# A message-passing kernel: finishing each group ahead of the next group's sums, and turning the last group run by run

## What was changed

The halves of a batch (512 nodes) are finished at once: low part and own row accumulate into the first 64 rows of the bank that holds the other parts, so one 512-column matmul does the first layer, and one copy takes it out. A group's two batches are both finished ahead of the next group's first sums; the one-hot of the second is written inside the sort of the first class. In the last group the sums are split in three runs (classes 0 to 2, 3, and 4 to 5), and each run is turned when it is split, into one PSUM bank for each of the four half batches; the second batch's one-hot goes into the buffer of the sign tiles. For that group DVE does mask and residual in one operation from PSUM, and each half is stored by itself. SP issues reloads and stores. A scratch tile is shared, and the bias row is loaded four times and not twice.

```diff
+    CUTS = {g: (2, 5) for g in range(len(GROUPS))}
+    CUTS[len(GROUPS) - 1] = (2, 3, 5)
     chunks, columns = {}, {}
     n_chunk = 0
     for g in range(len(GROUPS)):
@@ -133,13 +138,14 @@
         for k in range(NK):
             n = class_shape(g, k)[2]
             columns[g, k] = col
-            chunks[g, k] = (n_chunk, fill, fill == 0, fill + n == T)
+            chunks[g, k] = (n_chunk, fill, fill == 0, k in CUTS[g])
             fill, col = fill + n, col + n
             assert fill <= T
-            if fill == T:
+            if k in CUTS[g]:
                 n_chunk, fill = n_chunk + 1, 0
         assert fill == 0
     chunks_through = {g: max(chunks[g, k][0] for k in range(NK)) + 1 for g in range(len(GROUPS))}
+    LATE = len(GROUPS) - 1
     GC = T * max(len(bs) for bs in GROUPS)
...
             for c in range(2, NT // CH):
                 if c == T // CH:
                     sp.wait_ge(x_in, 16)
                     sp.dma_start(xh[:, T:NT, :], x_t[:, T:NT, :]).then_inc(x_in, 16)
+                if c == (NT - T // 2) // CH:
+                    for b in GROUPS[0]:
+                        reload_x(b)
+                    for b in GROUPS[0]:
+                        store(b)
                 load_adj(c)
                 if c >= T // CH and c % 2 == 0 and c // 2 - T // 2 < B:
                     b = c // 2 - T // 2
                     sp.dma_start(tables[b][N:N + 1, :], padrow[:, :]).then_inc(pad_out[b], 16)
+            for bs in GROUPS[1:-1]:
+                for b in bs:
+                    reload_x(b)
+                for b in bs:
+                    store(b)
+            for b in GROUPS[LATE]:
+                reload_x(b)
+            for b in GROUPS[LATE]:
+                for half in range(2):
+                    store_half(b, half)
...
-            def sort_class(g, k):
+            def sort_class(g, k, between=None, at=None):
...
+                    if depth == at:
+                        between()
...
+            def late_order(b):
+                dve.wait_ge(folded, unit_no(B - 1, PAIRS + 1) + 1)
+                for t in range(T):
+                    note(nc.vector.tensor_scalar(signs[:, t, :], descend[:, :], srec[:, b, t, R_OWN:R_OWN + 1], None,
+                                                 ALU.is_equal), late_hot_ready)
+            def finish_half(b, half):
+                n = finish_order.index(b)
+                j = half_no(b, half)
+                if half == 0:
+                    dve.wait_ge(xr_in[n % NY], 16 * (n // NY + 1))
+                    dve.wait_ge(out_done[n % NY], stores_before(n))
+                dve.wait_ge(y_ready, j + 1)
+                for i in range(HT):
+                    t = half * HT + i
+                    last = nc.vector.scalar_tensor_tensor(yb[:, n % NY, t, :], late_y(j)[:, i, :],
+                                                          mask[:, b * T + t:b * T + t + 1], xr[:, n % NY, t, :],
+                                                          ALU.mult, ALU.add)
+                    if i < HT - 1:
+                        note(last)
+                note(last, fin_ready)
             def finish(b):
                 at = finish_order.index(b) % NY
-                dve.wait_ge(y_out, quarter_no(b, FOLD - 1) + 1)
+                dve.wait_ge(y_out, half_no(b, 1) + 1)
                 dve.wait_ge(xr_in[at], 16 * (finish_order.index(b) // NY + 1))
                 note(nc.vector.tensor_tensor(yb[:, at, :, :], yb[:, at, :, :], xr[:, at, :, :], ALU.add), fin_ready)
...
+                if i == LATE:
+                    dve.wait_ge(flag_sum, 1)
+                    note(nc.vector.tensor_scalar(taken[:, :], flag_ps, 0.0, None, ALU.is_gt), flag_ready)
                 for k in range(NK):
-                    if k < len(back):
-                        back_order(back[k])
-                    sort_class(i, k)
+                    if k == 0 and back:
+                        back_order(back[0])
+                        sort_class(i, k, lambda: back_order(back[1]), 6)
+                    else:
+                        sort_class(i, k)
                     for b in unweighted:
                         weights(b)
                     unweighted = []
-                for b in back:
...
+                    if k < len(back):
+                        finish(back[k])
+                    if i == LATE and k == 0:
+                        late_order(GROUPS[LATE][1])
+                    if i == LATE and k == 1:
+                        back_order(GROUPS[LATE][0])
+            for b in GROUPS[LATE]:
+                for half in range(2):
+                    finish_half(b, half)
...
+            def turned_half(j, bank):
+                act.wait_ge(turned, j + 1)
+                if j >= 2:
+                    act.wait_ge(hidden, j - 1)
+                act.activation(o_sb[:, j % 2, :], bank, ACT.Copy).then_inc(turned_out, 1)
+            def hidden_half(j):
+                act.wait_ge(hidden, j + 1)
+                if j >= 2:
+                    act.wait_ge(y_ready, j - 1)
+                act.activation(h1_sb[:, j % 2, :], ps[:, 6 + j % 2, :], ACT.Relu, bias=b1s[:, 0:1]).then_inc(hidden_out, 1)
+            def whole_out(b):
                 n = finish_order.index(b)
+                js = [half_no(b, 0), half_no(b, 1)]
+                for j in js:
+                    turned_half(j, ps[:, 6 + j % 2, :])
+                for j in js:
+                    hidden_half(j)
                 if n >= NY:
-                    act.wait_ge(fin_ready, n - NY + 1)
...
+                    act.wait_ge(out_done[n % NY], stores_before(n))
+                for half, j in enumerate(js):
                     act.wait_ge(y_ready, j + 1)
-                    for i in range(2):
-                        t = 2 * q + i
-                        last = act.activation(yb[:, n % NY, t, :],
-                                              ps[:, 6 + j % 2, NF + i * C:NF + (i + 1) * C], ACT.Copy,
+                    for i in range(HT):
+                        t = half * HT + i
+                        last = act.activation(yb[:, n % NY, t, :], ps[:, 6 + j % 2, i * C:(i + 1) * C], ACT.Copy,
                                               scale=mask[:, b * T + t:b * T + t + 1])
                     last.then_inc(y_out, 1)
-            def store(b):
-                n = finish_order.index(b)
-                act.wait_ge(fin_ready, n + 1)
-                act.dma_start(out_t[:, b * T:(b + 1) * T, :], yb[:, n % NY, :, :]).then_inc(out_done[n % NY], 16)
+            def last_out():
+                js = [half_no(b, half) for b in GROUPS[LATE] for half in range(2)]
+                turned_half(js[0], late_bank(js[0]))
+                for j, after in zip(js, js[1:]):
+                    turned_half(after, late_bank(after))
+                    hidden_half(j)
+                hidden_half(js[-1])
...
                 back = GROUPS[i - 1] if i >= 1 else []
                 act.wait_ge(small_in, SMALL)
-                for b in unstored:
-                    store(b)
                 for b in back:
-                    reload_x(b)
+                    whole_out(b)
                 for k in range(NK):
-                    if k < len(back):
-                        half_out(back[k], 0)
-                        half_out(back[k], 1)
                     weigh(i, k)
                     split_sums(i, k)
-                unstored = back
...
+            last_out()
             for i in range(NY):
-                act.wait_ge(out_done[i], 16 * len(range(i, B, NY)))
+                act.wait_ge(out_done[i], stores_before(finish_order.index(GROUPS[LATE][i])) + 32)
             act.wait_ge(rows_stored, 16 * B)
...
-            def turn_quarter(b, q):
+            def turn(bank, hot, b, half, tiles, first, ends):
+                cols = slice(half * HALF_N, (half + 1) * HALF_N)
+                for n, (r, col) in enumerate(tiles):
+                    nc.tensor.matmul(bank, parts[:, col, 0:2 * C], hot[:, r, cols],
+                                     start=first and n == 0, stop=False, skip_group_check=True)
+                if first:
+                    for i in range(HT):
+                        nc.tensor.matmul(bank[0:C, i * P:(i + 1) * P], xh[:, b * T + half * HT + i, :], ident[:, :],
+                                         start=False, stop=False, skip_group_check=True)
+                for n, (r, col) in enumerate(tiles):
+                    last = nc.tensor.matmul(bank[0:C, :], parts[:, col, 2 * C:3 * C], hot[:, r, cols],
+                                            start=False, stop=ends and n == len(tiles) - 1, skip_group_check=True)
+                if ends:
+                    last.then_inc(turned, 1)
+            def hide(j):
+                pe.wait_ge(turned_out, j + 1)
+                nc.tensor.matmul(ps[:, 6 + j % 2, :], w1s[:, :], o_sb[:, j % 2, :], start=True, stop=True).then_inc(hidden, 1)
+            def to_y(j, bank):
+                pe.wait_ge(hidden_out, j + 1)
```

(167 more changed lines are left out.)

27 lines of the change are left out of this document (2 added, 25 removed).

## The program it belongs to

```python
def _weighted_nanquantile_agg(x, valid):
    vals = jnp.where(valid[..., None], x[:, None, :, :], big)
    sv = jnp.sort(vals, axis=2)
    mf = valid.sum(-1).astype(x.dtype)
    agg = jnp.zeros_like(x)
    for tau, wt in zip(TAUS, QWEIGHTS):
        pos = jnp.clip(tau * (mf - 1.0), 0.0)
        lo, hi = floor(pos), ceil(pos)
        frac = (pos - lo)[..., None]
        agg = agg + wt * (gather(lo) * (1.0 - frac) + gather(hi) * frac)
    ...

def _L0_gnn_ref(x, adj, mask, W1, b1, W2, b2):
    adj_d = _dilate_adj(adj, mask)
    agg = _weighted_nanquantile_agg(x, adj_d > 0)
    out = (1.0 + EPS_GIN) * x + agg
    h = jax.nn.relu(jnp.einsum('bnc,ch->bnh', out, W1) + b1)
    y = jnp.einsum('bnh,ho->bno', h, W2) + b2
    return y * mask[..., None].astype(dtp)

h = jnp.maximum(_layernorm(x, axis=-1), 0.0)
x = x + _L0_gnn_ref(h, adj, nodemask, W1, b1, W2, b2)
```

## Where the time went without the edit

| what | value |
| --- | --- |
| time, median of 3 | 589.05 us (586.54 to 590.78) |
| the profiled execution's own time | 588.19 us |
| its span | 586.5 us |
| PE busy | 427.7 us (73%) |
| DVE busy | 449.2 us (77%) |
| ACT busy | 278.0 us (47%) |
| POOL busy | 377.1 us (64%) |
| mean granted PE clock | 0.787 of full speed |
| chain that ended last, by engine | DVE 44%, PE 39%, ACT 8%, issue 4%, DMA 3%, SPq 2% |

### Profiler output for the unedited kernel

The page is one execution under the profiler, slowest core; times in us unless marked ns, Lnnn a source line. Parts: engine busy times, 40 slices in busy tenths (PEclk is TensorE's granted clock), DMA queues, the critical chain, the costliest instruction groups (busy, mean ns, idle before and its releaser), DMA issues.

```text
span 586.5 us, 10949 instructions
## 1 busy us (share of the span) xinstructions
PE 427.7 (73%) x3523; PEld 303.9 (52%) x3523; DVE 449.2 (77%) x1803; ACT 278.0 (47%) x842; POOL 377.1 (64%) x389
## 2 busy tenths in 40 slices
PE   3486969680064877839898767839798699987995
PEld 1273737370052554627675446536576467755674
DVE  3689998999999399999996189799999978842100
ACT  5566373734065725452527635212536826376332
POOL 5005777777777777777777787777777777740000
PEclk9997867686565877768777879687787787976978
DMA  8975975786114466672122361321412151112002
GB/s 276 272 285 147 142 240 170 193 144 208 25 22 25 23 170 203 185 196 55 25 24 22 27 203 27 60 53 33 23 26 25 21 99 24 25 20 53 20 0 40
DMA packets 56962, 56.20 MB, mean 96 GB/s; under 512 B 41284, under 2 KB 43204, under 8 KB 56900
## 3 DMA queue, kind: packets, MB, share of 16 engines
q1 hardware_dynamic: 12612, 35.77, 17.9%
q0 software_dynamic: 11008, 11.29, 17.0%
q10 hardware_dynamic: 33280, 8.39, 6.6%
HBM read 49.13 MB, written 6.29 MB: 95 GB/s over the span
## 4 chain that ended last, share of the span: by engine, by line
DVE 44%; PE 39%; ACT 8%; issue 4%; DMA 3%; SPq 2%; ACTq 0%; DVEq 0%
PE ps L1229 9%; DVE arena L768 8%; DVE arena L777 7%; PE ps L1250 5%; ACT arena L1024 5%; PE ps L1254 5%; DVE onehot L587 5%; PE ps L1169 4%; DMA adj_ring<-in_adj 3%; PE ps L1277 3%; PE ps L1269 3%; PE ps L1270 3%; PE ps L1257 2%; ACT parts L1040 2%; PE ps L1275 2%
## 5 line engine op out<-in xcount | busy, mean ns | idle before, releaser
L533 POOL DMA_INDIRECT arena<-table,nidx x344 | 369.2, 1073 | 144.4 <-issue 104.5
L1229 PE MATMUL ps<-arena,ident 128*128 128x128 f32 (+1 forms) x280 | 80.1, 460 | 59.0 <-ACT arena L1024 58.9
L768 DVE TENSOR_TENSOR arena<-arena 128x128 f32<-128x128 f32 (+1 forms) x416 | 110.4, 310 | 15.3 <-DMA arena<-table,nidx 9.7
L777 DVE TENSOR_TENSOR arena<-arena 128x128 f32<-128x128 f32 (+1 forms) x392 | 103.5, 306 | 1.2
L1229 PEld LDWEIGHTS ps<-arena,ident 128*128 128x128 f32 x280 | 60.6, 282 | 77.5 <-issue 44.5
L1024 ACT ACTIVATE arena<-arena,wgt 128x64 f32<-128x64 f32 x352 | 85.3, 336 | 30.7 <-DVE arena L777 30.7
L951 ACT ACTIVATE signs<-adj_ring,below 128x1024 f16<-128x1024 f32 x64 | 73.1, 1149 | 12.1 <-DMA adj_ring<-in_adj 11.4
L1250 PE MATMUL ps<-onehot,parts 128*128 128x256 f16 x256 | 42.0, 319 | 13.8 <-issue 9.9
L1157 PE MATMUL ps<-signs,eyes 128*128 128x256 f16 x256 | 50.9, 336 | 0.0
L1059 ACT ACTIVATE o_sb<-ps 128x256 f32<-128x256 f32 x32 | 12.3, 383 | 79.7 <-PE ps L1257 79.7
L587 DVE TENSOR_SCALAR onehot<-descend,srec 128x1024 f16<-128x1024 f16 x64 | 26.2, 479 | 29.4 <-PE ps L1257 29.4
(11 more groups left out here) (161 smaller groups left out, 621.3 us busy)
## 6 DMA issues: line engine op xcount, KB each, us to landing
adj_ring<-in_adj SPq DMA_DIRECT2D x64, 512.0 KB, 5.2
arena<-table,nidx POOLq DMA_INDIRECT x344, 2.8
table<-xh ACTq DMA_DIRECT2D x8, 256.0 KB, 2.7
h_rows<-xh ACTq DMA_DIRECT2D x8, 256.0 KB, 3.4
xr<-in_x ACTq DMA_DIRECT2D x8, 256.0 KB, 3.8
out<-yb ACTq DMA_DIRECT2D x8, 256.0 KB, 3.9
xh<-in_x SPq DMA_DIRECT2D x1, 256.0 KB, 3.0
table<-padrow SPq DMA_DIRECT2D x8, 0.2 KB
```

Source lines behind the costliest of these rows:

```text
L533: pool.indirect_dma_start(out=wires(g, k)[:, s, r * len(GROUPS[g]) + i, :], out_offset=None, in_=tables[b][:, :], in_offset=bass.IndirectO ...
L768: mins.append(note(nc.vector.tensor_tensor(G[:, mn, :, :], G[:, sa, :, :], G[:, sb_, :, :], ALU.min)))
L777: last = note(nc.vector.tensor_tensor(G[:, mx, :, :], G[:, sa, :, :], G[:, sb_, :, :], ALU.max), sorted_ready if (depth, j) == ends else None)
L1229: last = nc.tensor.matmul(bank[:, fill:fill + n, :], ident[:, :], G[:, where[r], :, :], start=first and r == 0, stop=False, skip_group_che ...
```

## Timing with the edit

The edit saved 2.9% of the run time.

The changed kernel took 569.55 us (median of 4, 568.94 to 570.38) beside 587.79 us before: ratio 0.9714, 95% interval 0.9679 to 0.9749; the quotient of the two medians, 0.9690, lies in it. The profiled execution's span is 567.8 us where it was 586.5.

The account below looks back on a forecast made before the run. POOL's gathers until about 522 us, then a serial PE and ACT tail, bound the kernel. Split at 538 plus about 23 us of tail ends at 561 of the span, or 563 us; range 554 to 573.

Parts of the forecast that it names:

- the four serial half batches behind the last split: Tail on PE and ACT after the last group's split: 47.5 us before, about 23 us after the change.
- PE's part: PE work behind the last split: about 4.2 us per half batch, 17 us for four, overlapped with ACT.
- the rest: Behind the last split besides PE's 17 us: copies, DVE's last step and a half-size store, 6 us.
- The first layer: On PE, per half batch: one pass over 512 columns, twice 0.70 or about 1.3 us.
- bias with second layer: On PE, per half batch behind the last split: stays at some 1.9 us.
- the remaining turn: On PE, two of eight tiles left per half batch: 4 matmuls of 512 columns, about 1.1 us.
- as about even: split at 538: Ahead of the last split: extra PE turns and earlier sorts, cheaper batches cancel; split at 538 us, 539.0 before.
- The gains it named: Ahead of the last split: each finished batch about 4 us cheaper, last sort step starting 8 to 10 us earlier.
- the forecast 15 us of PE: Ahead of the last sums: turning the last group's first runs costs PE some 15 us.
- the forecast had the change do nothing to the gathers: On POOL: gathers without a gap from about 50 to about 522 us, unaffected by the change.
- The way to the other side that was named: Finishing both batches first and turning between sums delays PE's last sums 15 plus 15 us; end about 593 us; slower 0.02.

## Review

### Why the forecast direction and time held, and which step missed

The main cause of the outcome is the part behind the last split of sums. It went from 47.6 us to 19.5 us. With the turns put back behind the last split and the old group order, so that finishing by halves, the last group's own banks, its residual on DVE and SP's transfers stayed, it was 37.5 us, the span 574.1 us and the ratio to the kernel before 0.9844. Turning the last group run by run as well, still in the old group order, gave 560.6 us and ratio 0.9547. The third part, finishing a whole group ahead of the next group's first sums with the second one-hot inside the first class's sort, gave 7 us back: 567.8 us and 0.9714 with it. It is not the order on PE and ACT that cost this: with that order kept, the one-hot moved behind the sort and each residual one class later, the span was 559.8 us.

The spans run 586.5, 574.1, 560.6 and 567.8 us, each from one execution. The medians of the times put the first step lower, at 10.2 us (586.47 to 576.29, taken together), and the other two at 13.6 us gained and 6.9 us lost. What SP's transfers and DVE's last residual are worth within the first step was not run apart.

| kernel | last split ends, us | behind it, us | span, us |
| --- | --- | --- | --- |
| before | 538.9 | 47.6 | 586.5 |
| changed | 548.3 | 19.5 | 567.8 |
| without DVE's wait in the sort | 540.3 | 19.5 | 559.8 |
| old group order | 541.0 | 19.6 | 560.6 |
| turns all behind the split | 535.7 | 37.8 | 573.5 |
| turns behind the split and old group order | 536.6 | 37.5 | 574.1 |
| class 3 summed ahead of the first turn | 550.7 | 19.6 | 570.3 |

Point by point:

- The forecast said that the four serial half batches behind the last split set the end and that the change cuts them to about 23 us. The mechanism held; the term was too large by 3.5 us, measured 19.5: PE's part took 14.8 us (forecast 17), the rest 4.7 (6). The first layer took 1.1 us for 512 columns (forecast 1.3) and bias with second layer 1.7 us (1.9); the remaining turn took the forecast 1.1 us. Two sums in it were slightly off: twice the 0.70 us of a quarter's first layer is 1.4 and not 1.3, and 1.1, 1.3 and 1.9 make 4.3 and not 4.2.
- The forecast took the gains and costs ahead of the last split "as about even: split at 538". This step failed: the split ended at 548.3 us. The gains it named were there where it looked for them. The last group's part of the program, which opens with finishing the group before it, began at 458.5 us and not at 470.5, 12 us earlier (forecast 8 to 10), and the two batches finished there took PE 15.9 and 14.4 us where they had taken 20.1 and 18.5 (forecast about 4 less each). But little of this reached the last split. With all turns of the last group put behind it, the split ended at 535.7, only 3.2 us ahead of the kernel before; there the chain of waits, followed back from the split, leads to POOL's last gather. The cost was larger than the forecast 15 us of PE: the turns of the first two runs took 13.1 and 4.4 us, and they put the split 12.5 us back.
- What the step left out is DVE. The second batch's one-hot stands in the middle of the first class's sort and shares its buffer with the first batch's; DVE waited 9.9 us there for PE, whose turn had itself just begun (in the kernel before, 6.2 us and between two sorts). The sort of class 2 ended at 514 us, PE stood idle 6.0 and 9.5 us ahead of the sums of classes 1 and 2, and the first run was split only at 523.0 us. From there PE had turns and sums almost without a gap to the end, so the lateness reached the last split. With the one-hot moved behind that sort, and each residual one class later, the wait was 0.7 us, the first run was split at 515.0 us, the last split came 8.0 us earlier, and the time was 562.51 us, ratio 0.9589. That kernel makes both edits together, but the residuals can be little of the 8 us: in the changed kernel each took 0.7 us on DVE, at 488.8 and 501.4 us, and waited for nothing. The 2.3 us by which the last split is still behind the forecast there stay open. DVE also writes two one-hots of 3.3 us each between 489 and 505 us, which the early turns need; what their place costs was not tried.
- Wait and early turns act together. With the turns behind the split, the changed group order, its wait included, and the old one gave nearly the same split, 535.7 and 536.6. The early turns put it back by 12.5 us in the changed order and by 4.4 us in the old one (541.0 against 536.6); in the old one they start at 515.8 us and not at 523.0, so more of them is done before the last gather, which starts at 526.7 there.
- Two other causes for the late split were tried. Turning 13 us on PE ahead of class 3 looks guilty, since ACT stands 11.4 us before that class's split; with class 3 summed first, its split came 10.0 us earlier and the last one 2.5 us later, ratio 0.9706, no gain. POOL's last gather was 5.5 us later than before, though the forecast had the change do nothing to the gathers; but in the kernel without DVE's wait it was only 1.0 us earlier than in the changed kernel while the split was 8.0 us earlier.
- The way to the other side that was named, late turns that delay the last sums, exists in part: with all turns behind the split, it ended 12.5 us earlier. But 18.3 us came back behind it, so turning early still earned 5.7 us here, and 13.5 us in the old group order.
- The two misses had opposite signs: 10.3 us later at the split, 3.5 us less behind it. The span was 567.8 us and not 561. That the time came this near is partly luck: with the late split and the forecast 23 us behind it, the span would have been 571.3 us.

### What to carry to other kernels

When work is moved ahead in one engine's program, look at who must write its operands, and into which buffer: an instruction put in the middle of another engine's long loop makes the whole loop wait for the buffer's last reader. Work moved into idle time of an engine is worth what it removes behind the last event less what it delays that event; in each trace both can be read, here by the end of the last split and what stands behind it. A large change of several parts should be undone part by part, since one part of this one, the order of DVE's work in the last group's sorts, cost 7 us that the others paid for.

### What the runs showed of the hardware

POOL's indirect gathers were slower while DVE compared wide tiles or wrote one-hots. Timelines of POOL and of DVE in the changed kernel:

```profile
471.02 1.68 POOL L589 DMA_INDIRECT arena<-table,nidx  x1 [0.30 <-issue]
...
510.62 1.16 POOL L589 DMA_INDIRECT arena<-table,nidx  x1 [0.30 <-issue]
...
519.00 0.99 POOL L589 DMA_INDIRECT arena<-table,nidx  x1 [0.30 <-issue]
```
```profile
469.32 3.26 DVE L643 TENSOR_SCALAR onehot<-descend,srec 128x1024 f16<-128x1024 f16 x8 [9.92 <-PE ps L1321]
...
510.49 0.76 DVE L828 TENSOR_TENSOR arena<-arena 128x256 f32<-128x256 f32 x2
...
524.50 0.49 DVE L828 TENSOR_TENSOR arena<-arena 128x128 f32<-128x128 f32 x2 [6.34 <-DMA arena<-table,nidx]
```

A gather took 1.16 us at 510.6 us, in the middle of the 128x256 min and max, and 0.99 us at 519.0 us, where DVE was idle; one that lay inside the writing of a one-hot took 1.68. Over all 344 gathers the mean went from 1073 to 1087 ns, 4.8 us in total, which is most of the 5.5 us by which the last one came later; whether DVE is behind these 4.8 us was not tried. The Trainium skill's page "GPSIMD Engine Reference", section Specifications, lists the engine's SBUF interfaces as shared with VectorE, with contention from DVE instructions in a 2-port perf mode or with two SBUF inputs; min and max have two such inputs, and there the trace agrees, by the 0.17 us above.

The same turn ran at two speeds within one batch. Timeline of PE and the windows of the two stretches (window, length, then busy time of PE, PEld, DVE, ACT and POOL, granted PE clock, DMA share, GB/s):

```profile
458.49 3.47 PE L1314 MATMUL ps<-onehot,parts 128*128 128x512 f16 x8 [0.89 <-ACT parts L1131]
...
464.63 1.90 PE L1314 MATMUL ps<-onehot,parts 128*128 128x512 f16 x8
```
```profile
458.50:461.90 3.40, 3.40 (x9) 1.02 (x9) 0.90 (x5) 0.00 (x0) 2.49 (x4) 0.53 0.08 21
464.70:466.50 1.80, 1.80 (x10) 0.67 (x9) 0.00 (x0) 0.60 (x1) 1.50 (x2) 1.00 0.21 25
```

Eight matmuls of 512 columns took 3.47 us at a granted clock of 0.53, almost all at 1.2 GHz, right after PE had waited for the splits with little work between, and 1.90 us at 1.00, the 2.4 GHz, in the second half's turn, directly behind the first. The Trainium skill's page "TensorE: Matmul & The Clock Gate", Part 1, says that "the default state is throttled, and activity releases the throttle"; the trace agrees, with 1.6 us lost in this one turn, the one that DVE was waiting for.
